# A graph kernel whose row table holds centred rows and their inverse root, multiplied after the gather

### What does this kernel compute?

```python
def reference(x, src, dst, edge_attr_16, edge_attr_3, ...):
    # graph attention with self loops, 4 heads: out = layernorm(x + elu(proj)) * gamma + beta
    x = _layernorm(x + _L0_gnn_ref(x, edge_index, edge_attr_16, ...))
    # per edge and feature: logits = (x@W1)[dst] - (x@W2)[src] + d(edge_attr_3); softmax per target;
    # out[dst] = sum a * ((x@W3)[src] + d)
    x = _layernorm(x + _L1_gnn_ref(src, dst, x, edge_attr_3, ...))
    return x

def _layernorm(x, axis=-1, eps=1e-05):
    m = jnp.mean(x, axis=axis, keepdims=True)
    v = jnp.var(x, axis=axis, keepdims=True)
    return (x - m) / jnp.sqrt(v + eps)
```

### What does the change do?

The dense stage no longer makes the normed row for the table. It writes the centred row and, as a 65th column, its inverse root; the table's rows have 260 bytes instead of 256, and the buffer of the centred rows is stored itself. The first stage scatters its rows with a 1 in that column. The last stage gathers into a buffer of its own, and VectorE multiplies each row by its 65th column into the buffer that TensorE turns; the new product stands first in VectorE's slot.

```diff
@@ def gnn @@
-    x1 = nc.dram_tensor("x1_table", [N, F], fp32, kind="Internal").ap()
+    x1 = nc.dram_tensor("x1_table", [N, F + 1], fp32, kind="Internal").ap()
...
@@ dense stage @@
-            yc = [sbp(f"yc{i}", [128, 8, F]) for i in range(4)]
+            yc = [sbp(f"yc{i}", [128, 8, F + 1]) for i in range(4)]
...
-            xr = [sbp(f"xr{i}", [128, 8, F]) for i in range(2)]
...
-                    sp.dma_start(node_rows(x1, u), xr[b][:, :, :].rearrange("p r f -> p (r f)")).then_inc(stored[b], 16)
+                    sp.dma_start(node_rows(x1, u), yc[u.off % 4][:, :, :].rearrange("p r f -> p (r f)")).then_inc(stored[b], 16)
...
                 def finish(u):
                     b = u.off % 2
                     dve.wait_ge(roots_made, u.count(3))
                     atleast(dve, stored[b], u.halves(0) * 32)
-                    nc.vector.tensor_tensor(xr[b][:, :, :], yc[u.off % 4][:, :, :],
-                                            w[b][:, 8:16].unsqueeze(2).to_broadcast([128, 8, F]), ALU.mult)
-                    nc.vector.tensor_tensor(orow[b][:, :, :], yc[u.off % 4][:, :, :],
+                    nc.vector.tensor_copy(yc[u.off % 4][:, :, F:F + 1], w[b][:, 8:16].unsqueeze(2))
+                    nc.vector.tensor_tensor(orow[b][:, :, :], yc[u.off % 4][:, :, 0:F],
                                             w[b][:, 16:24].unsqueeze(2).to_broadcast([128, 8, F]), ALU.mult)\
                         .then_inc(out_made, 1)
...
                 def add_scaled(u):
                     dve.wait_ge(scaled, u.count(1))
                     dve.wait_ge(x_rows_made, u.count(1))
-                    atleast(dve, out_made, u.count(-3))
-                    nc.vector.tensor_tensor(yc[u.off % 4][:, :, :], yb[:, :, :], pX[:, :].rearrange("p (r f) -> p r f", f=F),
+                    atleast(dve, stored[u.off % 2], u.halves(-1) * 32)
+                    nc.vector.tensor_tensor(yc[u.off % 4][:, :, 0:F], yb[:, :, :], pX[:, :].rearrange("p (r f) -> p r f", f=F),
                                             ALU.subtract).then_inc(y_made, 1)
...
@@ first stage @@
-            xr = [sbp(f"xr{i}", [128, 8, F]) for i in range(2)]
+            xr = [sbp(f"xr{i}", [128, 8, F + 1]) for i in range(2)]
...
+                        for b in range(2):
+                            nc.vector.memset(xr[b][:, :, F:F + 1], 1.0)
...
@@ last stage @@
+                raw = [sbp(f"raw{i}", [128, 4, F + 1]) for i in range(4)]
...
                     def gather(u, j):
                         pool.indirect_dma_start(
-                            out=pairs[u.off % 4][:, j, 0:F], out_offset=None, in_=x1,
+                            out=raw[u.off % 4][:, j, :], out_offset=None, in_=x1,
...
                     def turn(u):
-                        pe.wait_ge(gathered[u.off % 4], u.quarters(1) * 64)
+                        pe.wait_ge(rows_scaled, u.count(1))
...
+                    def scale_rows(u):
+                        dve.wait_ge(gathered[u.off % 4], u.quarters(1) * 64)
+                        atleast(dve, turned, u.count(-3))
+                        nc.vector.tensor_tensor(pairs[u.off % 4][:, :, 0:F], raw[u.off % 4][:, :, 0:F],
+                                                raw[u.off % 4][:, :, F:F + 1].to_broadcast([128, 4, F]), ALU.mult)\
+                            .then_inc(rows_scaled, 1)
...
                     def divide(u):
...
-                        nc.vector.tensor_tensor(off[:, :, :], sum_rows(u)[:, :, 0, :], inv[:, :, :], ALU.mult).then_inc(off_made, 1)
+                        nc.vector.tensor_tensor(off[:, :, :], sum_rows(u)[:, :, 0, :], inv[:, :, :], ALU.mult)
...
                     def refine_quotient(u):
-                        dve.wait_ge(off_made, u.count(1))
...
                         a, b, c = u.back(1), u.back(2), u.back(3)
 
+                        if u.valid(UNITS):
+                            scale_rows(u)
                         if a.valid(UNITS):
                             maxima(a)
```

More of the change, by code:

```diff
@@ L511, in square_y @@
                     atleast(act, s2_made, u.count(-1))
-                    nc.scalar.activation(q2[b][:, :, :], yc[u.off % 4][:, :, :], ACT.Square, scale=F ** -0.5).then_inc(y_squared, 1)
+                    nc.scalar.activation(q2[b][:, :, :], yc[u.off % 4][:, :, 0:F], ACT.Square, scale=F ** -0.5).then_inc(y_squared, 1)
                 def guess_roots(u):
@@ L938, in store @@
                         sp.dma_start(target_rows[:, at].rearrange("p (j f) -> p j f", f=F),
-                                     xr[b][:, :, :].rearrange("p (j s) f -> p s j f", s=2)[:, s, :, :]).then_inc(stored[b], 16)
+                                     xr[b][:, :, 0:F].rearrange("p (j s) f -> p s j f", s=2)[:, s, :, :]).then_inc(stored[b], 16)
                 def slot(u):
@@ L1159, in finish @@
                     atleast(dve, stored[b], u.halves(0) * 32)
-                    nc.vector.tensor_tensor(xr[b][:, :, :], yc[b][:, :, :],
+                    nc.vector.tensor_tensor(xr[b][:, :, 0:F], yc[b][:, :, :],
                                             wf[:, :].unsqueeze(2).to_broadcast([128, 8, F]), ALU.mult).then_inc(xr_made, 1)
@@ L1393, in gnn @@
                 (turned, copied, held, linear, topped, carried, fell_made, below_made, exps_made, term_made, summed,
-                 rows_made, ln_den_made, inv_made, off_made, quo_made, over_made, res_made, total_made, cen_made, sqr_made,
+                 rows_made, ln_den_made, inv_made, rows_scaled, quo_made, over_made, res_made, total_made, cen_made, sqr_made,
                  s2_made, ve_made, ln_made, guess_made, halves_made, gap_made, roots_made, out_made, cleared) = (
@@ L1397, in gnn @@
                          "turned", "copied", "held", "linear", "topped", "carried", "fell_made", "below_made", "exps_made",
-                         "term_made", "summed", "rows_made", "ln_den_made", "inv_made", "off_made", "quo_made", "over_made",
+                         "term_made", "summed", "rows_made", "ln_den_made", "inv_made", "rows_scaled", "quo_made", "over_made",
                          "res_made", "total_made", "cen_made", "sqr_made", "s2_made", "ve_made", "ln_made", "guess_made",
```

### Where does the old version spend its time?

One profiled execution on the slowest core, in us unless ns is written; L12 is line 12 of the kernel. 1 busy time (PEld: TensorE's weight loads), 2 busy tenths in 40 slices (PEclk: granted clock), 3 DMA queues, 4 the chain that ended last, 5 costly groups with the idle time before them and its releaser, 6 DMA issues. The chain is left out here.

```text
span 1893.7 us, 22589 instructions
## 1 busy us (share of the span) xinstructions
PE 1409.4 (74%) x5771; PEld 802.9 (42%) x5771; DVE 1471.0 (78%) x3112; ACT 822.7 (43%) x1870; POOL 1061.2 (56%) x1054
## 2 busy tenths in 40 slices
PE   6888888888886004888888881985877777777774
PEld 4666566666653000333333340774433333333331
DVE  2999999999997785788888881885877777776775
ACT  2877887888775000222222230553333333332322
POOL 3776777777674000155555555002677777777775
PEclk9999999999998555777777775787988888888886
DMA  2565665556655201011111110001222222222210
GB/s 83 178 190 184 194 189 185 183 188 193 189 183 134 52 0 37 20 43 44 43 44 44 42 40 19 4 5 39 49 46 55 49 50 50 57 51 52 51 40 14
DMA packets 163174, 156.87 MB, mean 83 GB/s; under 512 B 84788, under 2 KB 105403, under 8 KB 163048
## 3 DMA queue, kind: packets, MB, share of 16 engines
q1 hardware_dynamic: 131048, 125.34, 21.0%
q0 software_dynamic: 32000, 30.10, 8.0%
HBM read 71.30 MB, written 73.65 MB: 77 GB/s over the span
## 5 line engine op out<-in xcount | busy, mean ns | idle before, releaser
L428 POOL DMA_INDIRECT dense_pairs<-in_x_dram,gix x400 | 414.0, 1035 | 182.7 <-issue 128.5
L1438 POOL DMA_INDIRECT second_pairs<-x_table,gix x200 | 222.3, 1112 | 208.1 <-POOLq L1214 139.1
L1444 POOL DMA_INDIRECT out_dram<-second_orow,last_rows x200 | 213.0, 1065 | 76.8 <-issue 60.1
L454 PE MATMUL twin<-AC,dense_hb 128*128 128x256 f32 x784 | 193.6, 390 | 60.1 <-DVE dense_hb L606 60.1
L966 POOL DMA_INDIRECT x_table<-first_xr,first_stage x200 | 202.0, 1010 | 54.0 <-issue 53.7
L960 POOL COPY first_stage<-first_rows 128x4 int32<-128x4 int32 x50 | 10.0, 201 | 305.4 <-DVE first_xr L1160 173.2
L454 PEld LDWEIGHTS twin<-AC,dense_hb 128*128 128x128 f32 x784 | 141.6, 190 | 89.5 <-DVE dense_hb L606 74.1
L1007 PE MATMUL twin<-first_zb,Mstack 128*64 128x512 f32 x400 | 157.7, 881 | 0.0
L1091 DVE TENSOR_TENSOR first_zb<-twin,XT 128x512 f32<-128x512 f32 x200 | 130.6, 685 | 22.0 <-PE twin L999 20.9
L1593 DVE TENSOR_TENSOR_SCAN second_xe<-second_goes,second_xe,twin 64x512 f32<-64x512 bf16 x50 | 64.3, 1286 | 90.4 <-PE twin L1475 90.2
L999 PE MATMUL twin<-first_wt,headsel 24*128 24x512 bf16 x200 | 73.9, 494 | 80.8 <-DVE first_zb L1091 42.9
(11 more groups left out here) (267 smaller groups left out, 3524.0 us busy)
## 6 DMA issues: line engine op xcount, KB each, us to landing
dense_rows<-in_x_dram SPq DMA_DIRECT2D x98, 256.0 KB
x_table<-dense_xr SPq DMA_DIRECT2D x98, 256.0 KB, 2.8
out_dram<-dense_orow SPq DMA_DIRECT2D x98, 256.0 KB, 3.3
XT<-dense_turned SPq DMA_DIRECT2D x50, 256.0 KB, 2.6
dense_pairs<-in_x_dram,gix POOLq DMA_INDIRECT x400
target_rows<-first_xr SPq DMA_DIRECT2D x50, 128.0 KB, 2.2
second_pairs<-target_rows SPq DMA_DIRECT2D x50, 128.0 KB, 3.1
second_mask<-mask_rows SPq DMA_DIRECT2D x50, 128.0 KB, 2.8
```

The costliest lines, as they stand in the source:

```text
L428: pool.indirect_dma_start(out=pairs[b][:, j % 4, F * (j // 4):F * (j // 4) + F], out_offset=None, in_=x, in_offset=bass.IndirectOffsetOnAx ...
L454: last = nc.tensor.matmul(pGC[b][:, j * 256:(j + 1) * 256], hb[b][:, j * 128:(j + 1) * 128], AC[:, :], start=True, stop=True)
L1438: pool.indirect_dma_start(out=pairs[u.off % 4][:, j, 0:F], out_offset=None, in_=x1, in_offset=bass.IndirectOffsetOnAxis(ap=gix[:, 8 * u.of ...
L1444: pool.indirect_dma_start(out=out, out_offset=bass.IndirectOffsetOnAxis(ap=last_rows[:, 4 * u.off + j:4 * u.off + j + 1], axis=0), in_=oro ...
```

### How fast was the old version?

| | before |
|---|---|
| time, median of 3 runs | 1891.91 us |
| the profiled execution, its own time | 1895.69 us |
| its span in the profile | 1893.7 us |
| busy in the span: TensorE, VectorE, ScalarE, GpSimd | 74%, 78%, 43%, 56% |
| dense stage, 20 to 560 us: busy TensorE, VectorE, ScalarE, GpSimd | 462.53, 488.96, 423.32, 386.64 us |
| its granted TensorE clock, DMA share | 1.00, 0.58 |
| last stage, 1280 to 1880 us: busy TensorE, VectorE, ScalarE, GpSimd | 448.20, 438.67, 194.47, 428.68 us |
| its granted TensorE clock, DMA share | 0.86, 0.21 |

### What was predicted before the run?

The prediction took VectorE to pace the dense stage and GpSimd the last stage. From 1892 us it took off 33 us and added 20 us, giving 1879 us, with 1855 to 1906 us in 8 of 10 cases.

### Faster or slower?

Faster: a run takes 2.7% less time than it did.

The changed kernel takes 1840.57 us (median of 8 runs, 1837.01 to 1846.17) where the kernel before takes 1892.28 us (8 runs). The ratio is 0.973 with a 95% interval of 0.9715 to 0.9746: 51.7 us less, about four times the gain that was forecast.

What follows compares the result with a forecast made beforehand.

Steps and rivals of the forecast that it cites:

- The dense stage: Dense stage: VectorE sets the pace; a copy replacing a product saves 41 us over 98 slots, of which 33 us are kept.
- both terms: Dense stage: the 41 us of VectorE's time saved, and the cut for waits that leaves 33 us.
- GpSimd paces the last stage: Last stage: GpSimd sets the pace, waiting for hardly anything beside 43 us of issue between 1400 and 1600 us.
- The product fits into VectorE's wait: Last stage: most of the new 0.42 us product fits into VectorE's 33.5 us wait ahead of the target scan.
- The step that failed: Last stage: costs on GpSimd and TensorE together make the stage 20 us longer.
- 12 us of stalls on GpSimd: Last stage: GpSimd's operations grow beside VectorE's, an estimated 0.25 us in each of 50 units, 12 us.
- 8 us of delay on TensorE: Last stage: TensorE's falls start 0.9 us later, hurting only units at its lower clock, some 8 us.
- The forecast of the other side: Last stage: maximum and product behind the gather add 66 us over 50 units, about 1920 us; slower by over 0.3%: 0.24.
- Wider rows: Stores and scatters: rows of 260 bytes instead of 256 should cost little.

### Why was the prediction half right?

**Main cause.** The kernel became 51.7 us faster for two reasons of which only one was forecast. About 34 us come from VectorE's time in the dense stage. About 18 us come from the last stage, which was forecast to get 20 us longer: the product at the head of VectorE's slot delays the scan of the sums by about 1.1 us against GpSimd's run of gathers and scatters, and so out of the way of most gathers. With the last stage's part of the change alone, and nothing saved on VectorE, the kernel took 1872.89 us against 1891.51; with the scan's decay read from PSUM in the kernel before, so that the scan no longer holds GpSimd up, it took 1855.65 us.

**The dense stage: right, and by luck so close.** The estimate was 41 us by VectorE's saved time (a product of 600 ns from start to start for a copy put at 183 ns), cut to 33 us for waits. The stage's output rows came 34.6 us closer together, first to last. But both terms were too small: the copy took 175 ns and delayed the next start by only 84 ns, so that about 51 us of VectorE's time were saved, and about 16 us of it were lost again, 13 of them to longer waits for ScalarE. With an unused sum put where the product had been, the kernel took 1882.17 us against 1840.57. GpSimd's gathers of this stage grew with it, but VectorE's waits there ended with ScalarE and not with GpSimd, so it was VectorE's time.

**GpSimd paces the last stage: right.** Its gathers and scatters and their issue fill the stage after as before, and the stage followed their length: 435.3 us busy became 414.3, and the stage 17.8 us shorter.

**The product fits into VectorE's wait: right.** The target scan had waited 90.4 us in all; now it waits 2.8 us and the product 48.1 us for the gathers.

**The step that failed** was that the product adds 12 us of stalls on GpSimd and 8 us of delay on TensorE, "the last stage gets 20 us longer". It took the stalls of the kernel before as given and only added new ones. But the 1.96 us gather beside VectorE's scan of the sums was not a stray: 30 of 200 gathers took 1.6 to 1.96 us, and after the change 5 of 200 took over 1.25 us. In each of the 50 units VectorE's slot is held until the unit's fourth gather has landed, and GpSimd's operations follow one another at a fixed pace (0.30 us of issue between two), so the scan meets the same gather again and again. Before, the target scan, then VectorE's first operation on a unit's rows, began 2.28 us after the fourth gather's end (median of 42 units in the middle of the stage), and the scan of the sums 4.7 us behind it in the units where the granted clock of TensorE between the two was 1.00, its upper level; in 16 of the 42 units, all of these, it began 0.1 us ahead of the next unit's third gather. With the product the target scan begins 3.44 us after, and in 15 of 42 units the scan of the sums begins 1.2 to 1.3 us after that gather has started; in none does it begin within 0.3 us of the gather's start. The delay that was counted as a cost was the gain.

**The sizes of the costs.** Gathers beside the product itself (39 that it covered 0.17 us after they started) lost about 5 us in the trace, not 12. The 8 us on TensorE were not measured by themselves. With the collisions taken out of both kernels, by the scan's decay read from PSUM, the change makes the last stage 4.7 us longer in one execution of each, and about 6 us by the medians of the whole kernels less the 34 us of the dense stage: that is what the product and its place cost where nothing collides, instead of 20 us. The forecast of the other side, 66 us for the product on every unit, needed VectorE to pace the stage, and it does not.

**Wider rows: right.** No cost of 260 bytes is seen: the table's stores land in 2.2 to 3.0 us (medians of the three kernels with such rows) against 2.8 to 3.0 us in the three with 256 bytes, and the first stage's scatters take 1011 to 1015 ns against 1010 to 1012.

The Trainium skill bears on the failed step. Its page "SBUF — State Buffer", section "Who interferes with whom", says that a VectorE instruction with two inputs in SBUF contends with a GpSimd instruction that reads SBUF, and one with at most one SBUF input, outside the 2-port modes, does not. The runs here agree: with both inputs in SBUF the scan held gathers to 1.96 us, with one of them in PSUM no gather took over 1.25 us. The same section infers that one such operation, `tensor_tensor`, leaves descriptor generation alone. Here gathers issued by GpSimd, which also read their row numbers from SBUF, took up to 1.45 us beside the dense stage's `tensor_tensor` of two SBUF inputs, against a median of 0.95 us. So an indirect gather as a whole is not left alone; which part of it stood still, no run shows.

### What carries over to other kernels?

Where one engine paces a stage and another can hold it up, look at the spread of its operations' times and not at their mean: two groups (0.97 and 1.6 to 1.96 us here) are a sign of collisions. Here 25 long gathers fewer made the stage 18 us shorter, although 21.4 us of products were added to VectorE. Such collisions depend on the phase of the two engines, so an operation put in or taken out ahead of the blocking one can move the time by more than its own length; that it can move it the other way as far was not tried. It is better to take the collision away: one operand of the scan in PSUM instead of SBUF brought 36 us to the kernel before and 13 us to the changed one.

### What did the runs show of the hardware that was not expected?

A gather or scatter that the scan holds up ends a fixed time after the scan does, whatever its start: the 30 long gathers of the kernel before started 0.10 to 0.46 us into a scan and all ended 0.78 us after it, and the scatter at 1650.36 us of the changed kernel ended 0.83 us after it. An operation that starts very close behind the scan's start still goes through: 0.04 us behind, a scatter took 1.02 us; 0.10 us behind, a gather took 1.96 us. And it is not only scans: in the changed kernel gathers beside the new product, both inputs in SBUF, took up to 1.23 us, while in the dense stage none of the 128 gathers that the sums of squares of the centred rows covered 0.17 us after their start, one input in SBUF, took more than 0.03 us above the shortest, counted over the timelines of before and after. Gathers beside the product that the change took out of that stage, both inputs in SBUF, took up to 1.45 us.
